# Opening loads in quarters, and a reordered opening, in a two-layer graph attention kernel

### Which function is being tuned?

```python
def layer0(h, adj):                       # 8 heads of 32, n = 1024
    q = split_heads(h @ Wq.T + bq); k = split_heads(h @ Wk.T + bk); v = split_heads(h @ Wv.T + bv)
    scores = jnp.einsum('bhqd,bhkd->bhqk', q, k) / np.sqrt(32)
    scores = jnp.where(adj == 0, -jnp.inf, scores)
    attn = jax.nn.softmax(scores, axis=-1)
    return merge_heads(jnp.einsum('bhqk,bhkd->bhqd', attn, v)) @ Wo.T + bo

def layer1(x, adj):
    mi, mj = x @ W[:, :256].T, x @ W[:, 256:].T
    return deg * (mi + b) + adj @ mj      # deg: row sums of adj

x = layernorm(x + layer0(x, adj))
x = layernorm(x + layer1(x, adj))
```

### Which lines change?

x is loaded in four quarters of 256 columns with both of its 128-row chunks in one transfer, all on SyncE's queue; the weights of group 0 and the q/k bias go on ScalarE's queue. SyncE requests quarters 2 and 3, the weights of group 1, the identity, the v weights and the v bias once quarter 0 has landed. A projection runs per quarter. The order of group 1's pieces changes: its q piece is now the fourth piece, and one quarter of its first k piece is computed ahead of unit 0. On VectorE and ScalarE two pairs of opening operations change places.

```diff
@@ -45,9 +45,10 @@
 
 
 QUARTER = 2 * P
+QUARTERS = N // QUARTER
 EARLY = ((0, HALF), (HALF, N), (0, QUARTER))
 LATE = ((QUARTER, HALF), (HALF, N))
-QK_PIECES = tuple((kind, g, *EARLY[i]) for g, order in enumerate(((0, 2, 1), (0, 1, 2))) for i in order for kind in "kkq"[i])
+QK_PIECES = tuple((kind, g, *EARLY[i]) for g, order in enumerate(((0, 2, 1), (2, 0, 1))) for i in order for kind in "kkq"[i])
 FIRST_PIECES = 4
 
 EYES, EYE_BLOCKS = {"k": (2, 0), "q": (7, 6)}, 11
...
@@ -101,7 +102,7 @@
 
         probsT = sb("probsT", [P, OCT, NT, P])
         attnT = sb("attnT", [P, 2, G, 2 * P])
-        xT_sb = sb("xT_sb", [P, 2, DC, HALF])
+        xT_sb = sb("xT_sb", [P, QUARTERS, DC, QUARTER])
         rows = sb("rows", [P, NT, D])
         w_sb = sb("w_sb", [P, DC, 2 * D])
         parts = sb("parts", [P, 4, N], F32R)
...
@@ -172,7 +173,7 @@
 
         first_wq_in, eye_made = sem("first_wq_in"), sem("eye_made")
         wqk_in, bias_in, wv_in, ident_in_sem = [sem(f"wqk_in{g}") for g in range(G)], sem("bias_in"), sem("wv_in"), sem("ident_landed")
-        xT_in = [sem(f"xT_in{i}") for i in range(2)]
+        xT_in = [sem(f"xT_in{i}") for i in range(QUARTERS)]
         adj_in = [sem(f"adj_in{t}") for t in range(NT)]
         late_in, x_in, w_in = sem("late_in"), sem("x_in"), sem("w_in")
         sp_stacked = [[sem(f"sp_stacked{g}{h}") for h in range(HG)] for g in range(G)]
...
@@ -254,11 +255,15 @@
             def load(to, what, landed):
                 sp.dma_start(to, what).then_inc(landed, 16)
 
-            load(wqk_sb[:, 0, 0, :, :], wqk[:, 0, 0, :, :], wqk_in[0])
-            for half in range(2):
-                load(xT_sb[:, half, 0, :], xT[:, half, 0, :], xT_in[half])
+            for i in range(2):
+                load(xT_sb[:, i, :, :], xT[:, i, :, :], xT_in[i])
+            sp.wait_ge(xT_in[0], 16)
+            for i in range(2, QUARTERS):
+                load(xT_sb[:, i, :, :], xT[:, i, :, :], xT_in[i])
             load(wqk_sb[:, 1, :, :, :], wqk[:, 1, :, :, :], wqk_in[1])
+            load(ident[:, :], ident_in, ident_in_sem)
             load(wv_sb[:, :, :], wvT, wv_in)
+            load(bv_sb[:, :], bv.rearrange("(a n) -> a n", a=1).broadcast_to([P, D]), wv_in)
 
             stack(sp, False, lambda n: None)
             stack_late(sp, False)
...
@@ -290,7 +295,7 @@
             pool.tensor_copy(eyes[:, :], warm_up[0:DH, 0:1].broadcast_to([DH, EYE_BLOCKS * DH])).then_inc(eye_made, 1)
             pool.wait_ge(half_made, 1)
             for t in range(2):
-                pool.wait_ge(xT_in[t], 2 * 16)
+                pool.wait_ge(xT_in[2 * t + 1], 16)
                 if t == 1:
                     pool.wait_ge(ident_in_sem, 16)
                     pool.wait_ge(eye_made, 1)
...
@@ -376,15 +381,12 @@
 
         @block.scalar
         def _(act):
-            act.dma_start(xT_sb[:, 0, 1, :], xT[:, 0, 1, :]).then_inc(xT_in[0], 16)
+            act.dma_start(wqk_sb[:, 0, 0, :, :], wqk[:, 0, 0, :, :]).then_inc(wqk_in[0], 16)
+            act.dma_start(bqk_sb[:, :, :], bqk).then_inc(bias_in, 16)
             act.dma_start(wqk_sb[:, 0, 1, :, :], wqk[:, 0, 1, :, :]).then_inc(first_wq_in, 16)
-            act.dma_start(bqk_sb[:, :, :], bqk).then_inc(bias_in, 16)
-            act.dma_start(xT_sb[:, 1, 1, :], xT[:, 1, 1, :]).then_inc(xT_in[1], 16)
-            act.dma_start(ident[:, :], ident_in).then_inc(ident_in_sem, 16)
 
             act.wait_ge(zeroed, 1)
             act.activation(table_loader[:, :], warm_up[:, 0:1], ACT.Exp).then_inc(table_loaded, 1)
-            act.dma_start(bv_sb[:, :], bv.rearrange("(a n) -> a n", a=1).broadcast_to([P, D])).then_inc(wv_in, 16)
             act.wait_ge(bias_in, 16)
 
             def high_part(i):
...
@@ -427,9 +429,9 @@
 
             for i in range(3):
                 high_part(i)
-            for half in range(2):
-                keep_first_k(half)
+            keep_first_k(0)
             high_part(3)
+            keep_first_k(1)
 
             for u in range(STEPS):
                 o, at = divmod(u - RECIP_STEP - 3, OCT)
...
@@ -557,9 +559,9 @@
 
             low_part(0)
             low_part(1)
+            low_part(2)
             dve.wait_ge(first_q_spread, 1)
             nc.vector.tensor_copy(q_stack[0][:, 0, 0:QUARTER], first_q_bank).then_inc(first_q_kept, 1)
-            low_part(2)
             make_mask(0)
             low_part(3)
 
...
@@ -661,10 +663,10 @@
         def _(pe):
             def project(bank, kind, g, first, end):
 
-                half, cols = first // HALF, slice(first % HALF, first % HALF + end - first)
-                for c in range(DC):
-                    mm = nc.tensor.matmul(bank[:, 0:end - first], wqk_sb[:, g, "kq".index(kind), c, :], xT_sb[:, half, c, cols],
-                                          start=(c == 0), stop=(c == DC - 1))
+                for at in range(first, end, QUARTER):
+                    for c in range(DC):
+                        mm = nc.tensor.matmul(bank[:, at - first:at - first + QUARTER], wqk_sb[:, g, "kq".index(kind), c, :], xT_sb[:, at // QUARTER, c, :],
+                                              start=(c == 0), stop=(c == DC - 1))
                 return mm
 
             def project_v(i):
...
@@ -675,7 +677,7 @@
                     pe.wait_ge(wv_in, 2 * 16)
                 for t in range(4):
                     for c in range(DC):
-                        mm = nc.tensor.matmul(v_banks[i][:, t * P:(t + 1) * P], xT_sb[:, half, c, t * P:(t + 1) * P], wv_sb[:, c, g * P:(g + 1) * P],
+                        mm = nc.tensor.matmul(v_banks[i][:, t * P:(t + 1) * P], xT_sb[:, 2 * half + t // 2, c, t % 2 * P:(t % 2 + 1) * P], wv_sb[:, c, g * P:(g + 1) * P],
                                               start=(c == 0), stop=(c == DC - 1))
                 mm.then_inc(v_made, 1)
 
...
@@ -725,17 +727,23 @@
             pe.wait_ge(zeroed, 1)
             for _ in range(WARM_UPS):
                 nc.tensor.matmul(misc[:, 0:P], warm_up[:, :], warm_up[:, :], start=True, stop=True)
-            def piece(i):
-
-                if i in (0, 3):
+            def piece(i, quarters=(0, 1)):
+
+                kind, g, first, end = QK_PIECES[i]
+                if i in (0, 3) and 0 in quarters:
                     pe.wait_ge(wqk_in[i // 3], 16)
-                if i in (0, 2):
-                    pe.wait_ge(xT_in[i // 2], 2 * 16)
                 if i == 1:
                     pe.wait_ge(first_wq_in, 16)
-                if i >= FIRST_PIECES:
+                if i >= FIRST_PIECES and 0 in quarters:
                     pe.wait_ge(lo_made, i - FIRST_PIECES + 1)
-                project(piece_banks[i], *QK_PIECES[i]).then_inc(qk_made, 1)
+                for n in quarters:
+                    at = first + n * QUARTER
+                    if at < end:
+                        if i in (0, 2):
+                            pe.wait_ge(xT_in[at // QUARTER], 16)
+                        mm = project(piece_banks[i][:, n * QUARTER:(n + 1) * QUARTER], kind, g, at, at + QUARTER)
+                if first + (quarters[-1] + 1) * QUARTER >= end:
+                    mm.then_inc(qk_made, 1)
 
             def spread(kind, bank, first, end):
 
...
@@ -754,6 +762,7 @@
             piece(3)
             pe.wait_ge(lo_made, 3)
             spread("k", first_k_banks[1], HALF, N).then_inc(first_k_spread, 1)
+            piece(FIRST_PIECES, (0,))
 
             def multiply(u):
 
...
@@ -839,8 +848,8 @@
                 if scores_due and not octet_begins:
                     score(u, 1)
                 if u == 1:
-                    for i in range(FIRST_PIECES, len(QK_PIECES)):
-                        piece(i)
+                    piece(FIRST_PIECES, (1,))
+                    piece(FIRST_PIECES + 1)
                 if u in V_STEPS:
                     project_v(V_STEPS.index(u))
                 if u in Q_STEPS:
...
@@ -892,7 +901,7 @@
         "wvT": by_partition(np.asarray(L0_gnn_Wv).T), "bv": laid(L0_gnn_bv), "woT": by_partition(np.asarray(L0_gnn_Wo).T), "bo": laid(L0_gnn_bo),
         "wijT": by_partition(w1.reshape(D, 2, D).transpose(2, 1, 0).reshape(D, 2 * D)), "bias": laid(L1_gnn_b),
     }
-    cores = [{"x": by_partition(x[c]), "xT": laid(x[c].T.reshape(DC, P, 2, HALF).transpose(1, 2, 0, 3)), **shared} for c in range(CORES)]
+    cores = [{"x": by_partition(x[c]), "xT": laid(x[c].T.reshape(DC, P, N // 256, 256).transpose(1, 2, 0, 3)), **shared} for c in range(CORES)]
     nc = bacc.Bacc("TRN2", target_bir_lowering=False, num_devices=1)
     args = [nc.dram_tensor(n + "_dram", a.shape, mybir.dt.from_np(a.dtype), kind="ExternalInput").ap() for n, a in cores[0].items()]
     out = nc.dram_tensor("out_dram", (P, NT, D), F32, kind="ExternalOutput").ap()
```

### What did one profiled run look like?

How to read it: one execution, slowest core, us unless ns; L and a number is a source line. 1 busy time by engine, 2 the same in 40 slices (tenths; PEclk the granted TensorE clock), 3 DMA queues, 4 the chain that set the end, 5 groups by cost and what they waited for, 6 DMA issues and landing times.

```text
span 216.0 us, 4231 instructions; the slowest of 8 cores (212.4 to 216.0 us)
## 1 busy us (share of the span) xinstructions
PE 198.9 (92%) x1534; PEld 140.5 (65%) x1534; DVE 143.5 (66%) x290; ACT 144.1 (67%) x266; POOL 64.9 (30%) x122
## 2 busy tenths in 40 slices
PE   8498899999999999999999999999999989999950
PEld 7254598865775676766675567657566666586940
DVE  0024867598898978699784798886576861253670
ACT  2023678897997899599896779988676783111250
POOL 1116548739300460041030004103800414330260
PEclk9769999999999999999999999999999999999996
DMA  5864799988999300000000000000499000000022
GB/s 103 277 94 96 196 195 207 245 250 220 164 249 207 100 0 0 3 2 0 3 2 0 3 0 0 3 2 3 127 267 381 5 2 3 0 0 3 0 97 99
DMA packets 9092, 19.47 MB, mean 90 GB/s; under 512 B 2128, under 2 KB 3600, under 8 KB 8944
## 3 DMA queue, kind: packets, MB, share of 16 engines
q0 software_dynamic: 3936, 10.16, 20.6%
q1 hardware_dynamic: 4272, 8.20, 13.9%
q10 hardware_dynamic: 864, 0.85, 1.4%
HBM read 12.52 MB, written 1.05 MB: 63 GB/s over the span
## 4 chain that ended last, share of the span: by engine, by line
PE 61%; SPq 17%; DMA 8%; ACT 5%; DVE 3%; issue 3%; POOL 1%; POOLq 0%; DVEq 0%; ACTq 0%
PE turned L782 19%; PE pv L770 13%; SPq L224 11%; PE scores L795 8%; PE scores L804 6%; SPq L235 5%; DMA q_stack<-w_sb 5%; PE misc L713 4%; PE misc L693 3%; PE turned L713 3%; DMA xT_sb<-xT_dram 3%; ACT ring L462 3%; PE misc L666 2%; DVE probsT L599 2%; PE turned L666 1%
## 5 line engine op out<-in xcount | busy, mean ns | idle before, releaser
L575 DVE CUSTOM_DVE_ANT_0 ring<-scores,mask 128x1024 f32<-128x1024 f32 x64 | 77.6, 1213 | 7.3 <-PE scores L795 6.9
L782 PE MATMUL turned<-ident,ring 128*128 128x128 f32 x512 | 78.3, 277 | 3.1 <-ACT probsT L448 2.0
L462 ACT ACTIVATE ring<-ring,low 128x1024 f32<-128x1024 f32 x64 | 73.6, 1150 | 7.2 <-DVE low L575 7.2
L782 PEld LDWEIGHTS turned<-ident,ring 128*128 128x128 f32 x512 | 57.9, 140 | 27.4 <-issue 19.8
L795 PE MATMUL scores<-k_stack,q_stack 128*128 128x512 f32 x128 | 58.6, 471 | 1.4 <-DVE low L575 0.7
L448 ACT ACTIVATE probsT<-turned 128x512 f32<-128x512 f32 x64 | 38.1, 595 | 18.7 <-PE turned L782 14.0
L599 DVE COPY probsT<-turned 128x512 f32<-128x512 f32 x47 | 32.4, 689 | 20.7 <-PE turned L782 20.3
L770 PE MATMUL pv<-probsT,v_rows 128*32 128x256 f32 x512 | 34.1, 385 | 0.2 <-DVE probsT L599 0.2
L795 PEld LDWEIGHTS scores<-k_stack,q_stack 128*128 128x128 f32 x128 | 23.6, 190 | 2.4 <-DVE low L575 1.2
L318 POOL TENSOR_TENSOR guard<-sums,recip 128x8 f32<-128x8 f32 x8 | 1.6, 204 | 73.6 <-DVE recip L608 73.6
L770 PEld LDWEIGHTS pv<-probsT,v_rows 128*32 128x32 f32 x512 | 13.6, 109 | 15.0 <-issue 9.3
(11 more groups left out here) (100 smaller groups left out, 229.9 us busy)
## 6 DMA issues: line engine op xcount, KB each, us to landing
q_stack<-adjT_dram POOLq DMA_DIRECT2D x4, 512.0 KB, 7.6
k_stack<-adjT_dram POOLq DMA_DIRECT2D x4, 512.0 KB, 11.4
mask<-adj_dram POOLq DMA_DIRECT2D x6, 256.0 KB, 7.2
k_stack<-k_parts SPq DMA_DIRECT2D x8, 128.0 KB, 5.0
k_stack<-k_parts POOLq DMA_DIRECT2D x8, 128.0 KB, 4.7
rows<-x_dram SPq DMA_DIRECT2D x1, 1024.0 KB, 12.1
k_stack<-parts SPq DMA_DIRECT2D x6, 128.0 KB, 3.6
k_stack<-parts POOLq DMA_DIRECT2D x6, 128.0 KB, 3.3
```

What stands on the lines that cost most here:

```text
L462: act.activation(ring[:, e % RING, :], ring[:, e % RING, :], ACT.Exp, bias=low[:, e:e + 1], scale=-1.0, accum_out=sums[:, e // OCT % 2, e ...
L575: nc.vector.tensor_tensor_reduce(ring[:, e % RING, :], scores[:, e % 2, :], mask[:, query_tile(e), :], -SCALE, 3e38, ALU.add, ALU.min, low ...
L782: mm = nc.tensor.transpose(turned[j][:, c * P:(c + 1) * P], ring[:, t % RING, k * P:(k + 1) * P], ident[:, :])
```

### How fast was the old version?

| what | before |
|---|---|
| time, median of 3 runs | 216.62 us (216.44 to 219.34) |
| profiled execution: time / span of its slowest core | 217.81 / 216.0 us |
| spans of the 8 cores | 212.4 to 216.0 us |
| TensorE busy | 198.9 us (92%) |
| ScalarE busy | 144.1 us (67%) |
| VectorE busy | 143.5 us (66%) |
| GpSimd busy | 64.9 us (30%) |
| share of the chain that ended last: TensorE / SyncE's queue / DMA | 61% / 17% / 8% |

### What did the forecast say?

Bound taken: waits through SyncE's stack copies, from 17.91 us to a copy landing at 65.3 us, hanging on the opening. 2.6 us, half of up to 1.8 us, less 0.2 us, stated as 3.6 us, less DMA contention: 213.2 us (211.4 to 215.8).

### What happened to the run time?

Change in run time: +1.8%.

The kernel became slower: the ratio of its time to that of the kernel before is 1.0185, with a 95% interval of 1.0109 to 1.026. Two launches took 220.77 and 221.95 us, against a median of 216.6 us before. In some launches of every version a few cores run nearly throughout at about 0.8 of TensorE's full clock; these launches and cores, and launches over 1.5% above the fastest of their version, are left out of all ratios and comparisons. The forecast was 213.2 us.

A forecast was written before the change was run, and what follows sets the result against it.

The forecast's parts named there:

- The first real matmul near 5.7 us: Opening of TensorE: only 0.38 MB stands before the first matmul, so it starts 2.6 us earlier than 8.32 us.
- Quarters 2 and 3, requested only once quarter 0 has landed, at 10 to 10.7 us: Opening loads of x: TensorE waits for these two quarters, put at 10 to 10.7 us.
- 1.8 us won by the clock: Opening pieces on TensorE: up to 1.8 us more if the clock stays up, half given back waiting for quarters 2 and 3.
- The identity near 12.5 us: Opening, before the selections: with the identity requested later, the eyes' cast moves from 11.44 us to near 12.5 us.
- Moving the q piece and adding a quarter piece cancel: Order of pieces before unit 0: a q piece replacing a k piece and an added quarter piece, about 1 us each way.
- narrower matmuls cost 0.2 us: Opening projections on TensorE: the narrower matmuls cost some 0.2 us.
- The opening's gain is passed on to the end: From unit 0 and the stack copies to the end: the 3.6 us gain arrives, less some DMA contention.
- The strongest way to the other side: Opening: identity or quarter 3 lands only near 15 us, unit 0 starts at 20 us as before, giving 216.8 us.

### Why was the prediction wrong?

The forecast was a gain of 3.4 us, 213.2 us; the kernel took 220.8 and 222.0 us and lost 1.85% (1.1 to 2.6%), about 4 us. **The main cause is that quarters 2 and 3 of x are requested only after quarter 0 has landed**, so that on some cores TensorE waits for them and, in the launch profiled, then runs at half clock. With only these two requests moved ahead of the wait the ratio to the kernel before was 1.003 (0.9974 to 1.0086), with only the identity moved ahead it stayed at 1.0206 (1.0149 to 1.0264), and with the wait removed it was 0.9968 (0.991 to 1.0026). With the order of pieces put back and the late requests kept the kernel took 221.0 and 222.1 us.

- *The first real matmul near 5.7 us, 2.6 us earlier, hardly behind the warm-up, and the clock up for the first pieces.* Right: the first real matmul started at 5.66 to 6.45 us on the 8 cores (7.04 to 8.32 us before), after at most 0.48 us of idle time, and the first piece took 1.99 us on core 1, where on the slowest core before it took 3.75 us.
- *Quarters 2 and 3, requested only once quarter 0 has landed, at 10 to 10.7 us.* This is the step that failed. It put one time on all cores, and behind a landing near 5.7 us it leaves 4.3 to 5.0 us for a flight. In fact quarter 3 was there by about 10 us on cores 3 and 4, but on core 1 it took 7.11 us from request to landing and came at 13.6 us; on core 0 TensorE waited until 12.15 us. The trace of the kernel before had the longer flights. Its four loads of x were of the same 256 KB each; on its slowest core, and below it on core 1 of the changed kernel, they took:

```profile
DMA to landing us min/median/max: 5.4/6.9/8.5
...
DMA to landing us min/median/max: 3.6/5.5/7.1
```

  So the flights did not get longer (over all 8 cores the longest was 9.3 us before and 7.1 us after). But before, all of x was requested in the first 3.7 us, and the wait for its second half was 1.5 us at most. Waiting for one landing before requesting the next puts two flights in a row on the path, and both are unsteady. The launch ends with its worst core.
- *What an idle TensorE costs afterwards* was missing from the sum: of 1.8 us won by the clock half was to be given back by the waits, and nothing was set down for a clock that falls again behind them. On core 1 the waits from 6 us on add up to 4.1 us (0.48, 0.53, 2.77, 0.28), against 0.3 us on core 3. The groups from 13.64 us to unit 0 take 2.07, 1.64, 2.08, 1.22 and 2.08 us there, 9.1 us together; at core 3's durations (0.95 for half of its 1.89, then 0.95, 1.13, 0.72, 1.13) they take 4.9 us. So of the 7.8 us between the two cores about half is waiting and half is the clock of 0.50 behind it. This split is read from durations; no run isolated it, and it is not the same everywhere: with GpSimd's adjacency load held back one core waited 3.49 us for quarter 2 and went on at a clock of 1.00. The Trainium skill ("TensorE: Matmul & The Clock Gate", section "Part 1: The HAM clock gate") states that a monitor of the engine's activity gates its clock, 1.2 GHz when idle and 2.4 GHz when busy; the trace shows both levels, 0.50 on core 1 from 14 to 24 us, behind the waits, and 1.00 from 4 to 28 us on cores 3 and 4, whose longest wait in that stretch was 1.48 us. It also shows the lower level on a busy engine: core 1's was busy for 9.71 of those 10 us.
- *The identity near 12.5 us.* It was sized for one core too. GpSimd cast the eyes (the small blocks for the selections) at 10.60 to 15.55 us; on core 1 the identity, requested at 7.5 us, took 7.9 us, landing after quarter 3. Waiting for the eyes cost 0.96, 1.43 and 1.23 us on cores 2, 5 and 6, but freeing the identity alone brought nothing.
- *Moving the q piece and adding a quarter piece cancel; narrower matmuls cost 0.2 us.* Right in effect: undoing the order changed nothing that can be measured, and the first piece in eight 256-column matmuls took 1.95 to 2.19 us, in four 512-column ones 1.95 or 1.96 us on the cores that ran it at full clock before. The sum itself does not come out: 2.6 us, half of 1.8 us and less 0.2 us make 3.3 us, not the 3.6 us stated. That slip is small beside the miss.
- *The opening's gain is passed on to the end.* Right for a loss: between the two ends of the launch unit 0 7.8 us later is a span 7.8 us longer. For a gain only in part: where unit 0 starts early, unit 2 waits for head 1's stack copies, 1.45 us on core 3, 1.48 us on core 4 and 2.41 us on core 7 of the changed kernel, up to 2.96 us with quarters 2 and 3 requested ahead of the wait; in that version unit 0 came 2.7 us earlier than before and the span was 1.1 us shorter, both as means over the cores. The traces make this the likely reason why moving these two requests restores the old time and not the forecast one; no run took these waits away.
- *The strongest way to the other side* named this very event (quarter 3 or the identity near 15 us) and priced it at unit 0 at 20 us and 216.8 us. It came about, if somewhat earlier (identity used at 13.8 to 15.6 us), on cores 0, 1 and 6, and with the half clock unit 0 started at 20.8 to 22.2 us there.

What stays open is why the second flight is so uneven between cores. From 6 to 14 us cores 1 and 6 moved 120 and 119 GB/s, core 3 224 GB/s. That eight cores contend for the memory at that moment is argued only; holding back GpSimd's adjacency load, a large transfer of the core itself, left waits of 3.3 to 4.0 us on three cores. Core 1's DMA engines were not idle: from 10 to 12 us they were busy for 0.94 of the time and moved 63 GB/s, so each transfer took long. The Trainium skill ("HBM Reference", section "Specifications (TRN2)") states that the two cores of a pair share the bandwidth of their memory; no run here tells that apart, since all versions ran on all 8 cores.

### What carries over to other kernels?

A load that is requested only once another has landed puts its whole flight behind that landing, and on several cores the slowest flight counts, not the usual one: put the urgent load first in the queue, but do not hold the next ones back unless their arrival has slack. Take the price of a flight from the trace before, the long ones included: here 6.9 us in the middle and 8.5 us at worst on the slowest core, where 4.3 to 5.0 us were assumed. On core 1 waits of 4.1 us were followed by about 4 us lost at half clock, in another run a wait of 3.49 us by none, so give the clock a term with a range in any change that moves idle time. Look at every core: here two cores were 5.4 and 2.4 us faster than before and the kernel was slower.

### What did the runs show of the hardware that was not expected?

The 256 KB quarters of x, in one launch, took between 3.4 us (core 4) and 7.1 us (core 1) from request to landing; quarter 0 alone took 3.5 us on core 3 and 5.4 us on core 1. In the kernel before, which requests all of x at once, the 256 KB loads took between 3.9 and 9.3 us over the 8 cores. And a TensorE that was busy 9.71 of 10 us stayed at half clock for all of them (core 1 of the changed kernel, 14 to 24 us), while before, on the slowest core, a clock of 0.50 and 0.70 in the stretches 8 to 12 and 12 to 16 us had been back at 1.00 from 16 us on. Nor did the clock always fall: a wait of 3.49 us left it at 1.00 on one core, and waits of 2.75 and 2.96 us on two cores of one launch were followed by 16 matmuls that took 3.62 us on the one and 1.95 us on the other. What decides whether it falls and how soon it recovers, no run here isolates.
